# 1/sd in a PSUM bank for two layer normalisations on VectorE

## What was changed

`normalise(0, 0)` and `normalise(2, 0)` are given a PSUM bank. In the branch `if private:` VectorE first copies the half's four columns of `rstd` into columns 384 to 387 of the bank, and each of the four tiles is then computed by `scalar_tensor_tensor` with `h` (SBUF) as its first and the broadcast column in PSUM as its second tensor, in place of `tensor_scalar` with `h` alone and two columns from SBUF.

```diff
                 if i == HT:
-                    normalise(0, 0)
+                    normalise(0, 0, bank[3])
...
             candidate(1, 0)
-            normalise(2, 0)
+            normalise(2, 0, bank[4])
             low_part(2, 0)
```

## The computation

```python
def _layernorm(x, axis=-1, eps=1e-05):
    m = jnp.mean(x, axis=axis, keepdims=True)
    v = jnp.var(x, axis=axis, keepdims=True)
    return (x - m) / jnp.sqrt(v + eps)

h = _L0_tok_ref(x, L0_tok_W, L0_tok_b)              # patches (1024 x 768) @ W.T + b
h = h + _L0_attn_ref(_layernorm(h), ...)            # gated linear recurrence over 16 tokens
h = h + _L0_ffn_ref(_layernorm(h), ...)             # mixture of 8 experts, 2 chosen
h = h + _L1_attn_ref(_layernorm(h), ...)            # attention, 8 heads
h = h + _L1_ffn_ref(_layernorm(h), ...)             # mixture of 8 gated experts and a shared one
```

## Where the time went without the edit

| | before |
|---|---|
| median of 3 runs | 222.9 us |
| profiled execution | 223.03 us, span 221.2 us |
| TensorE (PE) busy | 197.1 us, 89% |
| VectorE (DVE) busy | 149.3 us, 67% |
| ScalarE (ACT) busy | 103.3 us, 47% |
| GpSimd (POOL) busy | 81.4 us, 37% |

### One profiled run, no edit

How to read it: one execution, slowest core, us unless ns; L and a number is a source line. 1 busy time by engine, 2 the same in 40 slices (tenths; PEclk the granted TensorE clock), 3 DMA queues, 4 the chain that set the end, 5 groups by cost and what they waited for, 6 DMA issues and landing times.

```text
span 221.2 us, 3987 instructions
## 1 busy us (share of the span) xinstructions
PE 197.1 (89%) x1362; PEld 171.7 (78%) x1362; DVE 149.3 (67%) x498; ACT 103.3 (47%) x302; POOL 81.4 (37%) x100
## 2 busy tenths in 40 slices
PE   0793997769999979997999999999999999999994
PEld 0793896669888758874769898889998889988894
DVE  0178367767896999778889727965554886455554
ACT  2000178935979977993945645332332322223320
POOL 5138129638284656547999512200000200000000
PEclk9999699979999999999999999999999999999999
DMA  5959991000000000000000000000000001000001
GB/s 150 415 190 413 402 420 61 1 0 3 0 1 3 1 1 0 3 0 4 0 0 3 0 3 1 0 0 3 1 0 3 0 0 47 3 0 0 1 3 47
DMA packets 3444, 12.10 MB, mean 55 GB/s; under 512 B 456, under 2 KB 1760, under 8 KB 2912
## 3 DMA queue, kind: packets, MB, share of 16 engines
q1 hardware_dynamic: 3088, 11.67, 13.8%
q10 hardware_dynamic: 336, 0.17, 0.3%
HBM read 11.32 MB, written 0.52 MB: 54 GB/s over the span
## 4 chain that ended last, share of the span: by engine, by line
PE 66%; DVE 11%; ACT 10%; DMA 4%; issue 4%; POOL 2%; DVEq 0%; ACTq 0%; POOLq 0%
PE bank L993 14%; PE bank L695 10%; PE bank L697 10%; PE bank L696 10%; PE bank L941 6%; DVE xn L1058 3%; PE bank L816 3%; DMA x_all<-in_x 3%; DVE x_all L1201 2%; PE bank L929 2%; ACT sqy L603 2%; PE bank L706 2%; PE bank L909 2%; DMA gru_w<-in_gru_w 2%; PE bank L843 1%
## 5 line engine op out<-in xcount | busy, mean ns | idle before, releaser
L679 ACT ACTIVATE gru<-bank 128x512 f32<-128x512 f32 x36 | 21.5, 598 | 56.2 <-PE bank L697 56.2
L993 PEld LDWEIGHTS bank<-m_w,gru 128*128 128x128 f32 x288 | 34.6, 192 | 2.0 <-issue 0.7
L993 PE MATMUL bank<-m_w,gru 128*128 128x128 f32 x288 | 35.0, 275 | 0.1
L1301 DVE TENSOR_TENSOR gru<-gru,bank 128x512 f32<-128x512 f32 x36 | 24.5, 686 | 13.9 <-PE bank L697 9.7
L1313 DVE SCALAR_TENSOR_TENSOR h<-bank,comb,h 128x128 f32<-128x128 f32 x72 | 20.3, 345 | 15.5 <-PE bank L993 15.4
L469 POOL TENSOR_TENSOR h<-h,x_all 128x512 f32<-128x512 f32 x15 | 19.2, 1280 | 12.7 <-DVE x_all L1201 9.1
L718 PE MATMUL bank<-x_all 128*128 128x128 f32 x96 | 15.5, 332 | 7.3 <-DMA x_all<-in_x 6.9
L718 PEld LDWEIGHTS bank<-x_all 128*128 128x128 f32 x96 | 14.9, 244 | 7.7 <-issue 7.4
L392 POOL TENSOR_TENSOR rstd<-ve,expo 128x4 f32<-128x4 f32 x8 | 8.5, 1067 | 30.1 <-DVE ve L1031 29.9
L603 ACT ACTIVATE sqy<-bank 128x128 f32<-128x128 f32 x64 | 16.8, 280 | 5.3 <-PE bank L816 5.3
L428 POOL TENSOR_TENSOR gw<-base_e,gwt 128x4 f32<-128x4 f32 (+1 forms) x4 | 5.3, 1330 | 36.7 <-DVE gwt L1329 36.6
(11 more groups left out here) (201 smaller groups left out, 458.1 us busy)
## 6 DMA issues: line engine op xcount, KB each, us to landing
m_w<-in_m_w SPq DMA_DIRECT2D x1, 2304.0 KB, 15.1
x_all<-in_x SPq DMA_DIRECT2D x1, 1536.0 KB, 7.1
x_all<-in_x SPq DMA_DIRECT2D x1, 1152.0 KB, 8.6
m_w<-in_m_w SPq DMA_DIRECT2D x1, 1152.0 KB, 17.3
m_w<-in_m_w SPq DMA_DIRECT2D x2, 512.0 KB, 4.8
x_all<-in_x SPq DMA_DIRECT2D x1, 768.0 KB, 6.1
att_w<-in_wkT SPq DMA_DIRECT2D x1, 516.0 KB, 5.3
att_w<-in_wqT SPq DMA_DIRECT2D x1, 512.0 KB, 4.5
```

What stands on the lines that cost most here:

```text
L679: act.activation(sa[:, q % 3], bank[q % 3][:], ACT.Silu).then_inc(silu_rdy, 1)
L993: ins = pe.matmul(y1(u, i)[:, i * D:(i + 1) * D], hid1[:, u % 2, c, i * P:(i + 1) * P], m1_w2[:, e, c], start=c == 0, stop=c == 1)
L1301: v.tensor_tensor(hid1[:, u % 2, c], sa[:, r], bank[3 + r][:], ALU.mult).then_inc(hid1_rdy, 1)
```

## Forecast, written ahead of the run

TensorE, busy 89% of the span, was taken to wait for VectorE at both places. Shorter operations (4.8 us) plus clock (2.4 us) gave 7.2 us, less 0.4 us for new encounters: 216.1 us, range 214.5 to 218.8.

## Measured

The edit saved 3.4% of the run time.

The kernel after takes 215.35 us (median of 4 runs, 215.31 to 217.33), against 223.36 us before (4 runs, 222.54 to 223.95). The ratio is 0.9656 with a 95% interval of 0.9613 to 0.9699: faster. The profiled execution took 215.32 us with a span of 213.5 us, so the spans differ by 7.7 us.

A forecast was written before the change was run, and what follows sets the result against it.

The forecast's parts named there:

- shorter normalisations at two places: VectorE's four operations before the first and third transposes: 2.6 us and 2.2 us removed, 4.8 us together.
- a higher TensorE clock behind them: Stretches after TensorE's two long waits run at full clock: 1.1 us and 1.3 us counted, 2.4 us in all.
- TensorE waits for VectorE at both places: Before the first and third transposes TensorE idles 3.90 and 3.49 us for normalised tokens, in the chain that ended last.
- The old form makes the operations long, and the new one costs what it costs at a later place: Form, not data, makes four operations take 3.95 and 3.54 us; with PSUM 1.12 us, about 1.31 us with copy and gap.
- Nothing else moves, as VectorE, ScalarE and GpSimd wait behind the same tiles: At both places, only the 4.8 us are removed; the three engines wait behind the same tiles.
- The shorter waits keep TensorE's clock up: Waits shrink to about 1.3 us; full clock saves 3.4 us behind both places, of which 2.4 us are counted.
- 0.4 us taken off for new encounters of operations: In the stages behind, operations starting at other moments meet other work; 0.4 us of the gain is deducted.
- So the clock should stay up.: Behind both places, waits of about 1.3 us should avoid the fall to 0.53 and 0.58 of 2.4 GHz.
- full clock term: The two stretches behind the waits take 1.9 and 2.4 us instead of 3.6 and 4.1, 3.4 us less.
- The strongest way to no gain: At both places PSUM operations are stretched beside GpSimd's large ones, only copies added: 223.3 us; chance within 0.5% 0.03.

## Afterwards

### Why the prediction was right

The prediction added up two terms, shorter normalisations at two places and a higher TensorE clock behind them, and said 216.1 us (214.5 to 218.8); the kernel takes 215.35 us. The outcome's main cause is that VectorE's old normalisations waited for GpSimd. Holding GpSimd back at the two places, with VectorE's operations untouched, took the kernel to 215.6 us from 223.96 us and the operations to 341 ns at the median from 1,076 ns, and the new operation with 1/sd left in SBUF stayed at 223.31 us with a median of 1,122 ns. So 1/sd in PSUM, read by the new operation, lets VectorE work while GpSimd works. Of the 7.7 us by which the span shrank, 4.9 us are the shorter operations and 2.8 us TensorE's clock.

- **TensorE waits for VectorE at both places.** Right. Its idle times of 3.90 and 3.49 us were ended by the normalised tiles, and both shrank to 1.26 us. This is why a gain on VectorE, busy for only 67% of the span, is a gain of the kernel.
- **The old form makes the operations long, and the new one costs what it costs at a later place.** The price is right, the cause only half told. The prediction took 1.12 us for four operations and 0.19 us for the copy, thus 4.8 us for both places; the transposes came 2.66 and 2.22 us earlier, 4.9 us together. GpSimd was indeed working at that later place: its addition ran from 61.79 to 63.07 us, the four tiles from 62.28 to 63.40 us. But the old form alone makes nothing long: with GpSimd held back it took 341 ns. It takes the old form and GpSimd's work together, and the prediction left that half out. The Trainium skill's page "SBUF — State Buffer", section "Who interferes with whom", says that `tensor_scalar` can take the ports that VectorE shares with GpSimd, that an operation with two SBUF inputs contends with GpSimd's reads, and that one with at most one SBUF input outside the 2-port modes does not. The three measured medians, 1,076, 1,122 and 343 ns beside GpSimd, agree with it. Whether the old operation ran in such a mode no run shows; without GpSimd beside it, it was no faster than the new one.
- **Nothing else moves, as VectorE, ScalarE and GpSimd wait behind the same tiles.** Not so for GpSimd. Its first two operations began at 18.29 and 19.51 us before and at 18.27 and 19.48 us after, whatever VectorE did. This cost nothing, since GpSimd still had 4.62 us of idle time behind them.
- **The shorter waits keep TensorE's clock up.** Right in direction, undersized. The prediction counted 2.4 us (1.1 and 1.3); the traces give 0.97 and 0.20 us at the first place and 1.63 us at the second, 2.8 us. It was the second place that was mis-sized: the distance from transposes to the first expert matmul fell from 3.83 to 2.20 us. (The range's lower end, said to hold the full clock term of 3.4 us, should have been 214.7 us: 222.9 less 4.8 and 3.4.) Filling TensorE's two waits with matmuls and changing nothing else shortened the span by the same 2.8 us (221.2 to 218.4 us).
- **0.4 us taken off for new encounters of operations.** Not borne out: the lead was 7.68 us at the first expert matmul and 7.7 us at the end.
- **"So the clock should stay up."** True of three runs in four. The fourth took 217.33 us at a mean granted clock of 0.983. With only the first place changed (219.02 us), the clock stayed at 1.00 after an idle time of 3.03 us and was granted 0.52 in another stretch, beside an idle time of 1.14 us; with GpSimd held back, 0.54 in that same stretch. So the length of one wait, from which the prediction argued, does not decide it, though after 3.90 and 3.49 us in the kernel before the clock was down to 0.53 and 0.58. The Trainium skill's page "TensorE: Matmul & The Clock Gate", section "What's actually happening", says that the clock depends on how busy the engine has been lately and that the same kernel varies from run to run; the spread of 0.96 to 0.985 over 13 runs of the kernel before agrees.

The strongest way to no gain was said to be that the new operations are stretched beside GpSimd too. The kernel with both inputs in SBUF is that case, and it shows that only the operand's place lay between the two outcomes: 223.31 us with 1/sd in SBUF.

What stays open is which of the old operation's accesses excludes GpSimd, the reading of its tile, that of its two columns or its writing. No run changed one of these alone, and none left the old operation and moved only its column to PSUM.

### What to carry to other kernels

Look at the spread of one VectorE operation's durations, not only at the mean: 337 to 1,932 ns for one shape, the long ones ending just after a GpSimd operation does, is waiting and not work. If such an operation feeds TensorE, either use an operation that takes one of its tensors from PSUM, which cost a copy of 0.15 to 0.17 us at each place here, or hold GpSimd back for that microsecond where it has idle time to give (it had 8.4 us behind the first place), which gained as much. Count what TensorE's clock does behind a shortened wait as a term of its own: here it was a third of the gain. And do not count on it in every run: one of the four had a lower clock and took 2 us more.

### What the runs showed that was not expected

- Without GpSimd beside it, `tensor_scalar` on a 128x128 fp32 tile took 341 ns and four of them 1.11 us; `scalar_tensor_tensor` with a PSUM input took 343 ns and 1.12 us. The old form had no speed of its own to lose.
- GpSimd's operations kept their length: its first two took 1.27 and 1.90 us in the kernel before and in the kernel after. The waiting was VectorE's alone there.
- The encounter also moved. VectorE's 128x4 subtraction before the first gates took 0.17 us before and, in the timeline of the kernel after, 0.97 us, ending as GpSimd's product does (44.35 + 1.28 = 45.63 us). It was not on the path: the lead did not change.

```profile
44.35 1.28 POOL L416 TENSOR_TENSOR gru<-gru 128x512 f32<-128x512 f32 x1 [2.00 <-DVE gru L1115]
...
44.70 0.97 DVE L1175 TENSOR_TENSOR gwt<-top 128x4 f32<-128x4 f32 x1
```
